# Attention scores in 32-row quadrants, each pair of products issued twice, in a fused Macaron block

## The chip, the cores and the metric

One core of one Trainium2 chip. The time is device microseconds of one execution of the whole kernel, as the median of several runs. A separate, profiled execution gave the trace.

## What is computed

The input is 8 sequences of 512 tokens with 128 features, float32. Three stages follow each other, each with a residual:

```python
x = x + 0.5 * ffn(layernorm(x))          # 8 experts, top 2, plus a shared expert, relu, 128 -> 512 -> 128
x = x + attention(layernorm(x))          # 16 heads of 8 features
x = x + 0.5 * ffn(layernorm(x))
```

with attention as

```python
Q, K, V = heads(x @ Wq + bq), heads(x @ Wk + bk), heads(x @ Wv + bv)
scores = einsum('bhqd,bhkd->bhqk', Q, K) / sqrt(8)
ctx = einsum('bhqk,bhkd->bhqd', softmax(scores), V)
return ctx @ Wo + bo
```

## The kernel before

The kernel is written for five engines by hand, each with its own program and semaphores. A first stage routes the tokens and computes the shared expert, a second runs 23 blocks of 512 sorted rows through the experts (`pe_blocks`, `pool_blocks`, `sp_blocks`), then comes attention (`pe_attention` and its fellows), then the feed-forward stage again.

**Precision by stacking.** A query or key is split in a high and a low part, each exact in the fast float32 format. Per head 24 rows are stacked, 3 x 8: for q high, high, low, for k low, high, high. One product over these 24 rows gives q times k to nearly full precision. SP moves the parts (`parts`) to stacks in DRAM and back (`stack`) as `q_st` and `k_st`. Four heads make one of four groups (G = 4, R = 4). In `q_st` the four heads of a group lie below one another, 96 rows, then 8 rows for the negated maxima of the scores in two parts, then 24 rows of zeros. In `k_st` each head has a 128-row tile of its own, with its 24 rows at the same place, ones at its two rows of maxima, and zeros elsewhere, so that a product over 128 rows takes only its head. POOL fills these zeros during the first expert stage (L810), SP writes the ones (L1263).

**Two kinds of scores.** `scores` (L923) computes 128 queries by 512 keys per entry; DVE takes the negated maximum over the keys of two such banks at once (L1089). The maxima are split, transposed on PE (L968), copied by DVE (L1119) and put into `q_st` by SP (L1228). `scores_t` (L934) then computes 128 keys by 512 queries with the maxima already subtracted, ACT takes the exponential (L1026), and `context` (L946) multiplies with the values: four heads at once, each in a 32-column strip of the array with its own 32 partitions of the output, float32 in two instructions per head.

**The order.** A round is one sequence, 64 steps = 4 groups x 4 blocks of keys x 4 heads; twelve rounds run from -2 to 9, most of them with helpers of neighbouring sequences. `scores_t` belongs to the sequence of the round, `scores` run 32 steps ahead (`entry_ahead`). Step s has, on PE in this order: the transposed product of s, the scores, at every step with s % 4 = 1 the context of the four steps before, and at the steps of a table one helper product:

```python
        MISC = {2: ("logit", -2, 0), 6: ("nmaxT", 0, 1), 10: ("turn", -1, G - 1), 14: ("ctxT", -1, 0),
                18: ("o", -1, 0), 22: ("nmaxT", 0, 2), 26: ("turn", 0, 0), 28: ("v", 1, 0), 31: ("xT", 2, 0),
                35: ("q", 2, 0), 39: ("nmaxT", 0, 3), 43: ("turn", 0, 1), 46: ("k", 2, 0), 50: ("count", -2, 0),
                54: ("nmaxT", 1, 0), 58: ("turn", 0, 2), 62: ("rT", -1, 0)}
```

In this text the product of a step with s % 4 = 2 is called the third transposed product, that of 3 the fourth, of 0 the first and of 1 the second, so that context comes right after the second. A transposed product waits until the exponential two steps before it is done (two banks), a score until DVE has read the pair two before (four banks), the context until its four exponentials are done. Before the change the scores are spread over the steps: one at s % 4 = 0, none at 1, one at 2, two at 3, and DVE's maxima stand at s % 4 = 3 and 0. For a projection ("q", "k") ACT adds the bias and rounds (L1051, L1063), and DVE subtracts (L1141), waiting for it in its own order.

**Other queues.** Ahead of everything SP loads the inputs, writes a 64 KB block of zeros (L1286) for `q_st`, and the 1820 KB of empty rows (L1288); POOL's first scatter of sorted rows (L772) waits for both by `pads_in`. POOL also scatters the experts' results (L795), and the first load of attention (`sp_pick`, L863) waits for the last of these.

## Time and profile before

| | us |
|---|---|
| median of 3 runs | 1118.27 |
| lowest and highest | 1114.38, 1118.54 |
| the profiled execution | 1123.19 |
| its span, first to last instruction | 1121.4 |

The profiled execution is 4.9 us over the median. Its page gives PE 959.7 us of busy time (86%), DVE 850.1 (76%), ACT 706.3 (63%), POOL 440.6 (39%), and a mean granted TensorE clock of 0.932 of full. A row of PE's timeline has the start of the first of its instructions, the time to the end of the last, and their number; starts of neighbouring rows tell the pace, while the durations of neighbours overlap. PEld is the loading of weights.

### The profile page before, as it was taken

The page shows a single profiled execution, that of the slowest core. Times are in us where ns is not written, and L with a number is a line of the kernel's source. Part 1 is how long each engine was busy: PE and PEld are TensorE (multiplying, and loading weights), DVE is VectorE, ACT ScalarE, POOL GpSimd, SP SyncE. Part 2 cuts the span into 40 slices and gives each one's busy share as a digit, 9 for nine tenths or more (in the row PEclk, how much of TensorE's full clock was granted, in tenths as well). Part 3 has the DMA queues.
Part 4 walks back from the last instruction along what each step waited for, and adds up shares of the span by engine and source line. Part 5 has one row for each costly group of instructions (what it writes and reads, how often), then busy time and mean ns, then how long its engine had stood idle before and what let it go on. Part 6 is the DMA issues. An engine that isn't in the chain of part 4 may idle for free. (4 is left out here: it accounts for less than half of the span.)

```text
span 1121.4 us, 19017 instructions
## 1 busy us (share of the span) xinstructions
PE 959.7 (86%) x4864; PEld 622.4 (55%) x4864; DVE 850.1 (76%) x1941; ACT 706.3 (63%) x1232; POOL 440.6 (39%) x443
## 2 busy tenths in 40 slices
PE   2789599999327899999999899999997579999986
PEld 2667377777213444455454545555543467777764
DVE  5867589999236778788787778878872569999868
ACT  0456478888211566666666566667665368888884
POOL 2777348888710000101302013130303616888840
PEclk9989789999756999999999899999999689999998
DMA  6113434454123213131413113131100344555325
GB/s 178 49 46 128 119 104 150 151 157 145 45 69 106 80 35 110 35 96 33 129 35 102 46 35 114 32 110 34 54 3 20 112 121 137 152 161 162 105 84 172
DMA packets 86883, 105.33 MB, mean 94 GB/s; under 512 B 14552, under 2 KB 52568, under 8 KB 86808
## 3 DMA queue, kind: packets, MB, share of 16 engines
q1 hardware_dynamic: 76824, 83.90, 25.2%
q0 software_dynamic: 9984, 20.60, 5.4%
q8 instruction: 27, 0.44, 0.2%
q14 instruction: 48, 0.39, 0.1%
HBM read 62.41 MB, written 41.45 MB: 93 GB/s over the span
## 5 line engine op out<-in xcount | busy, mean ns | idle before, releaser
L1026 ACT ACTIVATE sb_probs<-banks 128x512 f32<-128x512 f32 x512 | 289.3, 598 | 166.0 <-PE banks L934 156.4
L1089 DVE TENSOR_REDUCE sb_nmax<-banks 128x2 f32<-128x1024 f32 x256 | 305.5, 1218 | 28.6 <-PE banks L923 23.2
L934 PE MATMUL banks<-sb_xb,sb_xT 128*128 128x512 f32 x512 | 235.4, 462 | 8.3 <-ACT sb_probs L1026 6.9
L795 POOL DMA_INDIRECT expert_rows<-sb_y_rows,sb_result_i x184 | 196.8, 1070 | 50.3 <-issue 49.9
L923 PE MATMUL banks<-sb_xT,sb_xb 128*128 128x512 f32 x512 | 197.8, 426 | 20.5 <-DVE sb_nmax L1089 19.5
L706 DVE TENSOR_TENSOR sb_h_lo<-banks,sb_h_hi 128x512 fp32r<-128x512 f32 x248 | 165.4, 686 | 44.9 <-ACT sb_h_hi L409 44.2
L934 PEld LDWEIGHTS banks<-sb_xb,sb_xT 128*128 128x128 f32 x512 | 97.0, 190 | 154.5 <-ACT sb_probs L1026 137.3
L409 ACT ACTIVATE sb_h_hi<-banks 128x512 fp32r<-128x512 f32 x248 | 148.7, 599 | 13.7 <-PE banks L296 1.8
L470 POOL TENSOR_SCALAR sb_vare<-sb_mv 128x4 f32<-128x4 f32 x24 | 5.6, 232 | 354.6 <-DVE sb_mv L463 354.4
L946 PE MATMUL banks<-sb_probs,sb_v_st 128*32 128x512 f32 x1024 | 137.1, 607 | 6.1 <-ACT sb_ctx_raw L1031 3.9
L403 ACT ACTIVATE banks<-banks,sb_b_col 128x512 f32<-128x512 f32 x184 | 122.5, 666 | 30.7 <-PE banks L296 19.6
L923 PEld LDWEIGHTS banks<-sb_xT,sb_xb 128*128 128x128 f32 x512 | 100.4, 198 | 56.4 <-DVE sb_nmax L1089 35.6
L772 POOL DMA_INDIRECT sorted_rows<-sb_y_rows,sb_row_i x64 | 62.4, 976 | 97.6 <-DVE sb_row_i L541 80.4
L294 PE MATMUL banks<-sb_xb,sb_w_hi 128*128 128x512 f32 x184 | 85.7, 466 | 11.0 <-DVE sb_w_lo L690 5.5
L786 POOL TENSOR_TENSOR sb_w_lo<-sb_w_raw,sb_w_hi 128x512 fp32r<-128x512 f32 x46 | 59.8, 1300 | 57.8 <-DVE sb_w_hi L696 57.1
L295 PE MATMUL banks<-sb_xb,sb_w_hi 128*128 128x512 f32 x184 | 74.5, 405 | 0.0
L296 PE MATMUL banks<-sb_xb,sb_w_lo 128*128 128x512 f32 x184 | 74.1, 403 | 0.0
L772 POOL DMA_INDIRECT sorted_rows<-sb_xn,sb_row_i x64 | 62.8, 982 | 27.8 <-issue 17.9
L294 PE MATMUL banks<-sb_h_hi,sb_w_hi 128*128 128x512 f32 x184 | 73.2, 398 | 0.1
L296 PE MATMUL banks<-sb_h_hi,sb_w_lo 128*128 128x512 f32 x184 | 73.0, 397 | 0.0
L295 PE MATMUL banks<-sb_h_lo,sb_w_hi 128*128 128x512 f32 x184 | 72.3, 393 | 0.0
L403 ACT ACTIVATE banks<-banks,sb_bs_col 128x512 f32<-128x512 f32 x64 | 42.4, 662 | 25.4 <-PE banks L296 24.6
(169 smaller groups left out, 1536.9 us busy)
## 6 DMA issues: line engine op xcount, KB each, us to landing
sb_w_raw<-in_L_ffn_W_dram SPq DMA_DIRECT2D x92, 256.0 KB
sb_x_rows<-sorted_rows SPq DMA_DIRECT2D x46, 260.0 KB
sb_picked<-expert_rows SPq DMA_DIRECT2D x16, 512.0 KB, 4.7
sb_xb<-q_stacks SPq DMA_DIRECT2D x32, 192.0 KB
sb_xT<-k_stacks SPq DMA_DIRECT2D x128, 48.0 KB
sorted_rows<-sb_no_tokens SPq DMA_DIRECT2D x16, 260.0 KB, 2.5
q_stacks<-sb_qk_hi SPq DMA_DIRECT2D x14, 256.0 KB
k_stacks<-sb_qk_hi SPq DMA_DIRECT2D x14, 256.0 KB
```

Source lines behind the costliest of these rows:

```text
L294: pe.matmul(o, wh, xh, start=first, stop=False)
L295: pe.matmul(o, wh, xl, start=False, stop=False)
L296: return pe.matmul(o, wl, xh, start=False, stop=last)
L403: act.activation(bank[:, H_BANK + c, :], bank[:, H_BANK + c, :], ACT.Relu, bias=bias)\
L409: act.activation(h_hi[:, c, :], bank[:, H_BANK + c, :], ACT.Copy).then_inc(s["h_hi"], 1)
L706: dve.tensor_tensor(h_lo[:, c, :], bank[:, H_BANK + c, :], h_hi[:, c, :].bitcast(F32), ALU.subtract)\
L795: pool.indirect_dma_start(ys, bass.IndirectOffsetOnAxis(ap=result_i[:, par, j:j + 1], axis=0), y_rows[:, par, j, 0:D], None).then_inc(s["s ...
L923: mm = pe.matmul(bank[:, S_BANK + j % 4, :], q_st[:, g, qt * P:(qt + 1) * P], k_st[:, g, r, :], start=True, stop=True)
L934: pe.matmul(bank[:, ST_BANK + s % 2, :], k_st[:, g, r, kt * P:(kt + 1) * P], q_st[:, g, :], start=True, stop=True).then_inc(at["st_ps"], 1)
L946: mm = pe.matmul(heads(bank, r, RP)[:, CTX_BANK, :], v_st[:, par, kt, g * R + r, :], probs[:, (R * q + r) % RING, :], start=kt == 0, stop= ...
L1026: act.activation(probs[:, s % RING, :], bank[:, ST_BANK + s % 2, :], ACT.Exp).then_inc(at["probs"], 1)
L1089: dve.tensor_reduce(nmax[:, g % 2, r - 1:r + 1, qt], bank[:, slot2:slot2 + 2, :], AX.X, ALU.max, negate=True).then_inc(at["s_read"], 1)
```

## The change

The stacks of a group now have 32 rows per head, both for q and for k: 24 rows of parts, 2 for the maxima (in k: ones), 6 unused. Head r of the group lies in partitions 32 r to 32 r + 31 of both, so `scores` is a product over 24 rows and `scores_t` one over 26, each in its own 32-row quadrant. `k_st` is a quarter of its size; the fills on POOL and the constants that SP copied in are gone, and the padding rows of the four DRAM stacks are written at the start, 256 KB each, before the empty rows. SP loads a group's stacks in two DMAs of 256 KB instead of six, and puts the maxima in with four DMAs instead of one.

The scores move as well: all four products of a pair stand at each odd step s, behind its transposed product: entries s, s - 1, s, s - 1, thus each twice into the same bank, with a signal to DVE by the second issue of each. The entry s is in the same quadrant as the transposed product ahead of it. DVE takes the maxima of the pair at the odd steps, before the step's helper copy.

```diff
@@ -87,9 +87,8 @@
     ys = nc.dram_tensor("expert_rows", (TOP * T + 2 * BLK + 1, D), F32, kind="Internal").ap()
     HK = 3 * HD
-    q_dram, k_dram = [[nc.dram_tensor(f"{n}_stacks_{par}", (H, HK, SEQ), F32, kind="Internal").ap()
+    q_dram, k_dram = [[nc.dram_tensor(f"{n}_stacks_{par}", (H, RP, SEQ), F32, kind="Internal").ap()
                        for par in range(2)] for n in ("q", "k")]
-    zero_dram = nc.dram_tensor("zeros", (P - R * HK, SEQ), F32, kind="Internal").ap()
     ctx = ExitStack()
     with ctx:
@@ -165,9 +164,10 @@
         q_st = xb
-        k_st = xT[:, :, :].rearrange("p (g r) n -> p g r n", r=R)
-        MAX_ROW = R * HK
+        k_st = xT[:, 0:G, :]
+        HM = HK + 2
         v_st = sb("v_st", [P, 2, QT, G * R, RP])
         qk_hi = sb("qk_hi", [P, 2, SEQ], F32R); qk_lo = sb("qk_lo", [P, 2, SEQ], F32R)
         xnT = sb("xnT", [P, SEQ])
@@ -800,19 +800,11 @@
                     w2(k, par)
                 if exists(k - 3, count):
                     send(k - 3, 1 - par, half - 2 + par)
-                if s is ex[0] and isinstance(k, int) and k < count:
-
-                    if k == 0:
-                        pool.wait_ge(sh[0]["h_ps"], FC * NSH)
-                    if 2 <= k < count - 2:
-                        return
-                    g = k if k < 2 else k - count + 4
-                    pool.memset(k_st[:, g, :, :].bitcast(F32), 0.0).then_inc(at["init"], 1)
-
-                    if g == 1:
+                if s is ex[0] and isinstance(k, int):
+                    if k == 1:
                         pool.memset(v_st[:, :, :, :, :], 0.0).then_inc(at["init"], 1)
-                    if g == 3:
-                        pool.wait_ge(at["init"], 4)
+                    if k == 2:
+                        pool.wait_ge(at["init"], 1)
                         pool.memset(v_st[:, :, :, :, HD], 1.0).then_inc(at["init"], 1)
             steps(pool, 0, count + 3, 4, LOOP_END, body)
@@ -913,26 +905,26 @@
             return ap[RP * r:RP * r + rows]
         def pe_attention(pe):
-            def scores(b, j):
+            def scores(b, j, again):
                 g, qt, r = j // (QT * R), j // R % QT, j % R
-                if j % (QT * R) == 0:
-                    pe.wait_ge(stack_in[g % 2], 16 * (R + 2) * (G // 2 * b + g // 2 + 1))
-                if j % 2 == 0:
+                if j % (QT * R) == 1 and not again:
+                    pe.wait_ge(stack_in[g % 2], 16 * 2 * (G // 2 * b + g // 2 + 1))
+                if j % 2 and not again:
                     wait(pe, at["s_read"], STEPS // 2 * b + j // 2 - 1)
-                mm = pe.matmul(bank[:, S_BANK + j % 4, :], q_st[:, g, qt * P:(qt + 1) * P], k_st[:, g, r, :],
-                               start=True, stop=True)
-                if j % 2:
+                mm = pe.matmul(bank[:, S_BANK + j % 4, :], heads(q_st, r, HK)[:, g, qt * P:(qt + 1) * P],
+                               heads(k_st, r, HK)[:, g, :], start=True, stop=True)
+                if again:
                     mm.then_inc(at["s_ps"], 1)
             def scores_t(b, s):
                 g, kt, r = s // (QT * R), s // R % QT, s % R
                 if s % (QT * R) == 0:
-                    pe.wait_ge(nmax_in[g % 2], 16 * (G // 2 * b + g // 2 + 1))
+                    pe.wait_ge(nmax_in[g % 2], 16 * R * (G // 2 * b + g // 2 + 1))
                 wait(pe, at["probs"], STEPS * b + s - 1)
-                pe.matmul(bank[:, ST_BANK + s % 2, :], k_st[:, g, r, kt * P:(kt + 1) * P],
-                          q_st[:, g, :], start=True, stop=True).then_inc(at["st_ps"], 1)
+                pe.matmul(bank[:, ST_BANK + s % 2, :], heads(k_st, r, HM)[:, g, kt * P:(kt + 1) * P],
+                          heads(q_st, r, HM)[:, g, :], start=True, stop=True).then_inc(at["st_ps"], 1)
             def context(b, par, q):
@@ -1000,10 +992,12 @@
                         scores_t(t, s)
-                    for j in {0: (s - 1,), 1: (), 2: (s - 2,), 3: (s - 2, s - 1)}[s % 4]:
+                    for j, again in ((s, False), (s - 1, False), (s, True), (s - 1, True)) if s % 2 else ():
                         ahead, of = entry_ahead(t, j)
                         if exists(ahead, BATCH):
-                            scores(ahead, of)
+                            scores(ahead, of, again)
                     if s == 1 and exists(t - 1, BATCH):
                         context(t - 1, 1 - par, G * QT - 1)
                     if s % R == 1 and s > R and exists(t, BATCH):
@@ -1084,7 +1076,7 @@
             def maxima(b, j):
                 g, qt, r = j // (QT * R), j // R % QT, j % R
-                dve.wait_ge(at["s_ps"], STEPS // 2 * b + j // 2 + 1)
+                dve.wait_ge(at["s_ps"], STEPS * b + j + 1)
                 slot2 = S_BANK + j % 4 - 1
                 dve.tensor_reduce(nmax[:, g % 2, r - 1:r + 1, qt], bank[:, slot2:slot2 + 2, :],
                                   AX.X, ALU.max, negate=True).then_inc(at["s_read"], 1)
@@ -1115,7 +1107,7 @@
                     n = G * b + g
                     dve.wait_ge(at["nmaxT_ps"], n + 1)
-                    wait(dve, nmax_in[1 - g % 2], 16 * (G // 2 * b + (g + 1) // 2))
+                    wait(dve, nmax_in[1 - g % 2], 16 * R * (G // 2 * b + (g + 1) // 2))
                     dve.tensor_copy(nmaxT[:, :], m[0:2 * R * QT, 0:P]).then_inc(at["nmaxT"], 1)
                 elif what == "turn":
                     n = G * b + g
@@ -1169,8 +1161,8 @@
                             dve_top(dve, rt[1], t - 2, None, xr[:, par, :, :], TOP_AT.index(s) + 1)
                         if s in PLACE_AT:
                             dve_place(dve, rt[1], t - 2, None, PLACE_AT.index(s) + 1)
-                    if s % 4 in (0, 3):
-                        j = s - 1 if s % 4 == 0 else s - 2
+                    if s % 2:
+                        j = s
                         ahead, of = entry_ahead(t, j)
                         if exists(ahead, BATCH):
                             maxima(ahead, of)
@@ -1211,22 +1203,18 @@
                     sp.wait_ge(at["st_ps"], STEPS * (b - 1) + QT * R * (g + 1))
                     alone(sp)
                 elif g >= 2:
-                    sp.wait_ge(at["s_ps"], QT * R // 2 * (g - 2) + 1)
-                sp.dma_start(q_st[0:MAX_ROW, g, :].bitcast(F32),
-                             q_dram[par][R * g:R * (g + 1)].rearrange("r x n -> (r x) n")).then_inc(stack_in[g % 2], 16)
-                sp.dma_start(q_st[MAX_ROW:P, g, :].bitcast(F32),
-                             zero_dram)\
-                  .then_inc(stack_in[g % 2], 16)
-                for r in range(R):
-                    sp.dma_start(k_st[HK * r:HK * (r + 1), g, r, :].bitcast(F32), k_dram[par][R * g + r])\
+                    sp.wait_ge(at["s_ps"], QT * R * (g - 2) + 1)
+                for st, of in ((q_st, q_dram), (k_st, k_dram)):
+                    sp.dma_start(st[:, g, :].bitcast(F32), of[par][R * g:R * (g + 1)].rearrange("r x n -> (r x) n"))\
                       .then_inc(stack_in[g % 2], 16)
             def maxima(b, g):
                 n = G * b + g
                 sp.wait_ge(at["nmaxT"], n + 1)
                 alone(sp)
-                sp.dma_start(q_st[MAX_ROW:MAX_ROW + 2 * R, g, :].bitcast(F32), nmaxT[:, :].bitcast(F32))\
-                  .then_inc(nmax_in[g % 2], 16)
+                for r in range(R):
+                    sp.dma_start(q_st[RP * r + HK:RP * r + HM, g, :].bitcast(F32),
+                                 nmaxT[2 * QT * r:2 * QT * (r + 1), :].bitcast(F32)).then_inc(nmax_in[g % 2], 16)
             def parts(b, par, first=0, last=G):
@@ -1257,11 +1245,6 @@
             for b in range(2):
                 sp_pick(sp, 0, b, b)
-            sp.wait_ge(at["init"], G + 2)
-            for r in range(R):
-                row = MAX_ROW + 2 * r
-                sp.dma_start(k_st[row:row + 2, :, r, :].bitcast(F32), probs[0:2 * G, 4, :])\
-                  .then_inc(stack_const, 16)
             steps(sp, FIRST_ROUND, ROUNDS, LOOP[0], LOOP[1], round_)
@@ -1282,13 +1265,15 @@
             assert len(loads) == LOADS
             for to, of in loads:
                 sp.dma_start(to, of, allow_slow_non_contiguous=True).then_inc(const_in, 16)
-            sp.wait_ge(dve_const, 1)
-            sp.dma_start(zero_dram, probs[MAX_ROW:P, 0, :]).then_inc(pads_in, 16)
+            sp.wait_ge(dve_const, 2)
+            for par in range(2):
+                for of, value in ((q_dram, 0), (k_dram, 4)):
+                    sp.dma_start(of[par][:, HK:RP, :], probs[:, value, :]).then_inc(pads_in, 16)
             sp.wait_ge(pool_const, POOL_CONSTS)
             sp.dma_start(xs[PAD:ROWS, :].rearrange("(b p s) d -> p b (s d)", b=PAD_BLOCKS, p=P),
                          no_tokens[:, :, :].rearrange("p s d -> p (s d)").unsqueeze(1).to_broadcast([P, PAD_BLOCKS, SUB * W]))\
               .then_inc(pads_in, 16)
-            sp.wait_ge(pads_in, 32)
+            sp.wait_ge(pads_in, 16 * PADS)
             sp_blocks(sp, ex[0], 0, NEX)
             sp_attention(sp)
             sp_blocks(sp, ex[1], 1, NEX)
```

On PE, in the middle of a round, this is how two blocks of context stand with the small transpose (L968) between the third and the fourth transposed product. Before (L946 context, L934 transposed products, L923 scores):

```order
L946 MATMUL banks<-sb_probs,sb_v_st 32x512 [waits ctx_raw_att,probs_att]
L946 MATMUL banks<-sb_probs,sb_v_st 32x512 x3
L934 MATMUL banks<-sb_xb,sb_xT 128x512 [waits probs_att]
L923 MATMUL banks<-sb_xT,sb_xb 128x512 [waits s_read_att]
L934 MATMUL banks<-sb_xb,sb_xT 128x512 [waits probs_att]
L923 MATMUL banks<-sb_xT,sb_xb 128x512
L923 MATMUL banks<-sb_xT,sb_xb 128x512 [waits s_read_att]
L968 MATMUL banks<-sb_ident,sb_nmax_parts 32x128 [waits nmax_parts_att,q_att]
L934 MATMUL banks<-sb_xb,sb_xT 128x512 [waits probs_att]
L923 MATMUL banks<-sb_xT,sb_xb 128x512
L934 MATMUL banks<-sb_xb,sb_xT 128x512 [waits probs_att]
L946 MATMUL banks<-sb_probs,sb_v_st 32x512 [waits probs_att]
```

And now (L938 context, L926 transposed products, L915 scores, L960 the small transpose):

```order
L938 MATMUL banks<-sb_probs,sb_v_st 32x512 [waits ctx_raw_att,probs_att]
L938 MATMUL banks<-sb_probs,sb_v_st 32x512 x3
L926 MATMUL banks<-sb_xb,sb_xT 128x512 [waits probs_att] x2
L915 MATMUL banks<-sb_xT,sb_xb 128x512 [waits s_read_att]
L915 MATMUL banks<-sb_xT,sb_xb 128x512 x3
L960 MATMUL banks<-sb_ident,sb_nmax_parts 32x128 [waits nmax_parts_att,q_att]
L926 MATMUL banks<-sb_xb,sb_xT 128x512 [waits probs_att] x2
L915 MATMUL banks<-sb_xT,sb_xb 128x512 [waits s_read_att]
L915 MATMUL banks<-sb_xT,sb_xb 128x512 x3
L938 MATMUL banks<-sb_probs,sb_v_st 32x512 [waits probs_att]
```

The two scores of the even entries have left the gaps between the transposed products; four score products stand in one piece behind the fourth and four behind the second, these last directly ahead of the context.

On SP, between the maxima of one group and of the next (L1228 maxima, L1215, L1217 and L1221 the stacks), before:

```order
L1228 DMA sb_xb<-sb_nmaxT 8x4x128
L1215 DMA sb_xb<-q_stacks 96x512
L1217 DMA sb_xb<-zeros 32x512
L1221 DMA sb_xT<-k_stacks 24x512 x4
L1228 DMA sb_xb<-sb_nmaxT 8x4x128
```

And now (L1216 maxima, L1208 the stacks):

```order
L1216 DMA sb_xb<-sb_nmaxT 2x4x128 x4
L1208 DMA sb_xb<-q_stacks 128x512
L1208 DMA sb_xT<-k_stacks 128x512
L1216 DMA sb_xb<-sb_nmaxT 2x4x128 x4
```

Six stack DMAs have become two, one DMA of maxima has become four.

## Rows read from the trace of the kernel before

**Rows 1.** The groups of instructions by line, 365 to 834 us: busy us, mean ns | idle before, releasers
```profile
L1089 DVE TENSOR_REDUCE sb_nmax<-banks 128x2 f32<-128x1024 f32 x241 | 287.8, 1218 | 24.9 <-PE banks L923 19.7 <-issue 4.3
L1026 ACT ACTIVATE sb_probs<-banks 128x512 f32<-128x512 f32 x481 | 272.1, 598 | 159.1 <-PE banks L934 150.0 <-issue 5.7
...
L923 PE MATMUL banks<-sb_xT,sb_xb 128*128 128x512 f32 x481 | 179.0, 407 | 12.6 <-DVE sb_nmax L1089 12.2
L946 PE MATMUL banks<-sb_probs,sb_v_st 128*32 128x512 f32 x952 | 127.5, 607 | 5.0 <-ACT sb_ctx_raw L1031 3.9
L923 PEld LDWEIGHTS banks<-sb_xT,sb_xb 128*128 128x128 f32 x481 | 92.1, 192 | 38.0 <-DVE sb_nmax L1089 23.7 <-issue 4.7
```

**Rows 2.** Busy time in the stretch 365 to 834 us (us, busy and count per engine, granted clock, DMA)
```profile
365.00:834.00 469.00, 445.36 (x2415) 237.97 (x2414) 376.88 (x745) 308.60 (x560) 65.08 (x75) 0.98 0.22 64
```

**Rows 3.** PE's timeline, one period in mid attention: start us, us, engine, line, tiles, count
```profile
446.71 1.07 PE L946 MATMUL banks<-sb_probs,sb_v_st 128*32 128x512 f32 x8
447.71 0.50 PE L934 MATMUL banks<-sb_xb,sb_xT 128*128 128x512 f32 x1
...
448.30 0.48 PE L934 MATMUL banks<-sb_xb,sb_xT 128*128 128x512 f32 x1
448.62 0.63 PE L923 MATMUL banks<-sb_xT,sb_xb 128*128 128x512 f32 x2
449.08 0.40 PE L934 MATMUL banks<-sb_xb,sb_xT 128*128 128x512 f32 x1
449.32 0.39 PE L923 MATMUL banks<-sb_xT,sb_xb 128*128 128x512 f32 x1
449.55 0.42 PE L934 MATMUL banks<-sb_xb,sb_xT 128*128 128x512 f32 x1
449.90 1.06 PE L946 MATMUL banks<-sb_probs,sb_v_st 128*32 128x512 f32 x8
...
451.47 0.60 PE L973 MATMUL banks<-sb_ident,sb_ctx_raw 128*128 128x128 f32 x4
451.82 0.48 PE L934 MATMUL banks<-sb_xb,sb_xT 128*128 128x512 f32 x1
```

**Rows 4.** The timeline of the last round, where no scores are left
```profile
840.38 1.06 PE L946 MATMUL banks<-sb_probs,sb_v_st 128*32 128x512 f32 x8
...
841.37 0.73 PE L934 MATMUL banks<-sb_xb,sb_xT 128*128 128x512 f32 x2
...
841.91 2.28 ACT L1026 ACTIVATE sb_probs<-banks 128x512 f32<-128x512 f32 x4 [0.82 <-PE banks L934]
...
843.48 1.06 PE L946 MATMUL banks<-sb_probs,sb_v_st 128*32 128x512 f32 x8
```

**Rows 5.** The lines of transposed products and of scores, first and last start
```profile
L934 PE MATMUL banks<-sb_xb,sb_xT x512: 387/477/799, 364.8 to 858.1; 128*128 128x512 f32 x171
...
L923 PE MATMUL banks<-sb_xT,sb_xb x512: 387/396/1415, 337.3 to 833.5; 128*128 128x512 f32 x171
```

**Rows 6.** The timeline around a projection's rounding: DVE, then PE
```profile
536.36 0.69 DVE L1141 TENSOR_TENSOR sb_qk_lo<-banks,sb_qk_hi 128x512 fp32r<-128x512 f32 x1 [2.22 <-ACT sb_qk_hi L1063]
...
538.49 0.50 PE L923 MATMUL banks<-sb_xT,sb_xb 128*128 128x512 f32 x1 [0.68 <-DVE sb_nmax L1089]
```

**Rows 7.** POOL's timeline at the end of the first expert stage
```profile
290.31 1.82 POOL L810 MEMSET sb_xT<- 128x2048 f32 x1
...
306.37 0.96 POOL L795 DMA_INDIRECT expert_rows<-sb_y_rows,sb_result_i  x1 [0.30 <-issue]
```

**Rows 8.** POOL's timeline at the start, and the DMA issues to landing
```profile
25.45 1.23 POOL L772 DMA_INDIRECT sorted_rows<-sb_xn,sb_row_i  x1 [9.12 <-DMA sorted_rows<-sb_no_tokens]
...
sorted_rows<-sb_no_tokens SPq DMA_DIRECT2D x1, 1820.0 KB, 8.6
...
zeros<-sb_probs SPq DMA_DIRECT2D x1, 64.0 KB, 4.2
```

**Rows 9.** SP's timeline at the entry to attention
```profile
334.12 1.61 SPq L1221 DMA_DIRECT2D sb_xT<-k_stacks  x4
```

More of the change, by code:

```diff
@@ L209, in macaron @@
         nmax_in = sem2("nmax_in")
-        qk_out = sem("qk_out"); stack_const = sem("stack_const")
+        qk_out = sem("qk_out")
         stack_in = sem2("stack_in")
@@ L767, in pool_scatter @@
             if f == 0 and b == 0:
-                pool.wait_ge(pads_in, 32)
+                pool.wait_ge(pads_in, 16 * PADS)
             pool.wait_ge(s["rows"], b + 1)
@@ L1012, in round_ @@
                         misc(t, par, s)
-            pe.wait_ge(stack_const, 16 * STACK_CONSTS)
             pe.wait_ge(ex[0]["rows"], 2 * NEX)
@@ L1019, in macaron @@
         QK_PARTS = 2 * 3
-        STACK_CONSTS = R
         def act_attention(act):
@@ L1360, in _ @@
             act.wait_ge(dve_const, DVE_CONSTS)
-            act.wait_ge(at["init"], G + 2)
+            act.wait_ge(at["init"], 2)
             act_attention(act)
@@ L1384 @@
 DVE_CONSTS = 10
+PADS = 5
 _INS = ["L0_attn_x", "L0_attn_Wq", "L0_attn_bq", "L0_attn_Wk", "L0_attn_bk", "L0_attn_Wv", "L0_attn_bv",
```

## The prediction

> **What bounds the kernel now.** I read first the groups of instructions by line in the attention stage, 365 to 834 us. No engine is full by itself: DVE's maxima take 287.8 us of 469, ACT's exponentials 272.1, and ACT sits idle for 150.0 us waiting for PE's transposed scores, while PE waits for DVE's reading of a score bank at most 12.2 + 23.7 us [rows 1]. PE shows 445.36 busy us of 469 at a granted clock of 0.98 [rows 2], but that is not throughput. The pace comes from the order in which one in-order engine meets the exponentials.
>
> So I read PE's timeline, from one block of context products (L946) to the next; one such block per four steps, called a period here. With the scores in it: context starts at 446.71, the third transposed product at 447.71, the first at 449.08, the second at 449.55, context again at 449.90, thus 3.19 us; products of one kind of array shape follow each other every 0.23 us, and the change from a full-array product to the 32-column context costs 0.35, that is 0.12 more [rows 3]. Late in the last round no untransposed scores are left. There the period is still 3.10 us: context 840.38, third transposed product 0.99 later, ACT starts on it 0.54 later, two exponentials of 0.57, then 0.43 from the second transposed product to context at 843.48 [rows 4]. Hence two limits lie almost on each other. One is this **ring** context, transposed product, two exponentials, transposed product, context, 3.10 us, in which the scores take no part as long as they stand in the wait for the exponentials. The other is PE's own sum, 3.19 us, to which each helper product (transpose, projection, routing) adds its length: with four transposes of 0.35 us between third and fourth (451.47 to 451.82) the same sum is 3.5 [rows 3].
>
> The transposed products run from 364.8 to 858.1 us and the scores to 833.5 [rows 5]: 480 steps, 120 periods, in 469 us or 3.91 us each. The rest above 3.19 is helpers, and waits for DVE such as the one where DVE stood 2.22 us for ACT's rounding of the projection and PE then 0.68 us for DVE [rows 6].
>
> **The change, term by term.** *Scores.* 512 products over 128 rows become 1024 over 24 rows each. The four of a pair now stand together behind the odd transposed product. Of quadrants, the trace before shows nothing; the nearest row is the context, whose products, four per block in two instructions each, use four column strips: 952 instructions of 607 ns mean would be 578 us in series and took 127.5 us of busy time [rows 1]. So strips do run at once, weights included, and I take it that the two row strips of a pair do too. Each pass over the pair then costs 0.23 us, two passes 0.46, against 0.46 for two scores now: on PE's sum no change. The bounds are 0.23 (a second pass hidden) and 0.92 (four in series). The Trainium skill (TensorE: Matmul & The Clock Gate, Part 3) says the same of both directions, with starts about 4 ns apart; by it a pair's pass would be 0.234 us and the sum would stay.
>
> The place matters more. The pair after the step's second transposed product stands between it and the context, which is in the ring: 3.10 + 0.46 = 3.56 us. The pair after the fourth product stands in the wait for exponentials and costs nothing; if that cover went, 0.46 more. Against that, PE's own sum no longer decides: where a helper stands after the third product, it delays the fourth, and a fourth product later than the end of the third's exponential delays the ring. The fourth's exponential starts 1.00 + 0.23 + 0.12 + m + 0.12 + 0.50 = 1.97 + m after context, the third's ends at 1.00 + 0.54 + 0.57 = 2.11, so a helper of length m adds m - 0.14. The two 0.12 are changes of array shape which the helpers, full-array, did not cost before: the scores and their neighbours are now row strips. The table of helpers puts nine longer ones per round at this place: 3.56 + m - 0.14 = 3.42 + m, against 3.17 + m before (3.19 less the little transpose in it), +0.25 each. Three are the single small transpose: 3.56 against 3.19, +0.37. Four periods have theirs elsewhere, where the slack of about 0.4 us takes them: 0. A round gains 9 x 0.25 + 3 x 0.37 = 3.4 us, 7.5 rounds 25 us. The cost of a shape change could be nothing or twice 0.12: 9 x 0.24 x 7.5 = 16 us less or more.
>
> *DVE's maxima.* Two clumped reductions per four steps become one behind each odd step, 1.22 us each, and a bank pair is read before a helper's copy is waited for, not after. Part of the 35.9 us of waits (a ceiling, the two columns may cover the same time [rows 1]) goes. Between none and all, I take a quarter, 9 us, as the two projections per round remain ACT's work and DVE still waits for them; what is late next is the ring. Attention: 25 - 9 = **+16 us**.
>
> *POOL.* Four zero fills of 1.82 us go. The last two stand in a gapless run of scatters whose last begins at 306.37 and on which the attention's start waits [rows 7]: -3.7 us. The first two and the moved fills of the values lie early, beside expert work: 0. Bounds -7.3 and 0.
>
> *The start.* In place of 64 KB, 1 MB of padding rows is written ahead of the 1820 KB block that POOL's first scatter waits for (9.12 us, until 25.45), and POOL then scatters without a gap up to the experts. Landing took 4.2 us for 64 KB and 8.6 us for 1820 [rows 8], 2.5 us per MB, so 960 KB more are 2.4 us, and three issues more 1.4; they overlap in part: **+2.9**, between 1.4 and 5.3.
>
> *Stack loads.* SP issues two DMAs per group instead of six; the four for k take 1.61 us [rows 9]. At the entry to attention PE waits for the first group: -1.5. Later ones have 16 steps of cover: 0. The negated maxima go out in four DMAs instead of one, some 1.5 us more on SP, needed ten steps later: 0, and if they came late, SP's queue would hold the next stack too. Vanished constants of k wait behind nothing: 0.
>
> Sum: 16 - 3.7 + 2.9 - 1.5 = +13.7 us on the profiled execution's 1123.2, so 1136.9; that execution is 0.4% above the median of 1118.3, so **1132 us**. Half a per cent, 5.6 us, is about what a measurement of this kernel tells from no change.
>
> **Rivals.** *Faster: the waits go.* If the evened maxima free PE of all 35.9 us, attention is 25 - 36 = -11, and with half of the shape changes free another -8: 1118.3 - 19 - 2.3 = **1097 us**. It decides when the mean period falls under 3.88 us. For it: in its order DVE reads each pair before it waits for ACT, and a period with a small helper took 3.19 us already where DVE was not late [rows 3]. Against: the ring's 3.56 is a floor under every period.
>
> *No overlap.* If row strips run in series, four scores cost 0.92, the ring is 3.10 + 0.92 = 4.02 and PE's sum 3.19 + 0.92 = 4.11 + helpers, against 3.19 + helpers: 0.9 x 120 = +108 us, some **1225 us**. Against it stand the column strips. This is also the case where the instruction does not become a quadrant product at all.
>
> *Loads do not hide.* Weight loads of 192 ns run under the full-array product ahead: otherwise 0.23 us pitch, with 0.19 of loading, could not be [rows 1, 3]. Should a strip's second weights wait until that strip's running product is through, each of two hand-overs in the ring takes 0.19 longer, 0.38 x 120 = 46 us on top: 1132 + 46 = **1178 us**. The Trainium skill (TensorE: Matmul & The Clock Gate, Part 3) has this rule, that a load passes a running product only in another row group. By that rule the time would be this rival's; the trace disagrees for the full array, the quadrants are not shown.
>
> *The clock falls.* PE keeps 0.98 to 1.00 in attention [rows 2]; at half of it every product doubles, the ring grows by about 0.87 (context) + 0.42 (two transposed) + 0.46 = 1.75 us a period, 210 us in 120: some **1342 us**. PE will not be idle longer than now, so I give little.
>
> **How the numbers follow.** The forecast's case, overlap with the scores in the ring and 1124 to 1164 us, has 0.48; as high as 1164 with double shape changes and no wait gone (+48 - 2). The same mechanism landing within half a per cent, 1113 to 1124, has 0.15. The faster rival 0.20. Loads not hidden 0.07, no overlap 0.07, clock 0.03. Slower is 0.48 + 0.17 = 0.65. The range 1100 to 1185 leaves out the last two rivals and the lower half of the faster one.
>
> **What would show it.** Right: pairs of L915 start at once and pass in 0.23; the second product of a step and context lie 0.9 us apart rather than 0.35 to 0.43; periods with only the small transpose are 3.5 to 3.6; PE's waits for maxima under 30 us; last scatter of the experts 3.7 us earlier relative to their start; first scatter at 28 to 29 us. Wrong: starts of a pair 0.2 us or more apart, a mean period under 3.88, the clock under 0.9 in 400 to 800 us, or waits of L926 for the four small DMAs.

## The result, and the profile after

The changed kernel takes 1454.47 us (median of 4 runs, 1445.94 to 1457.78), the kernel before 1118.4 beside it: 1.3001 times, 95% interval 1.2933 to 1.3069. The forecast was 1132 us and at most 1185. The case that came true is the rival to which I gave 3 in 100: **the clock falls**, and it costs more than I had priced it.

The first thing to look at is the page's row of the granted clock, in 40 slices of the changed kernel's span:

```profile
PEclk9997999955555555555555555555555556999998
```

Outside attention it is about as before, inside it stands at 0.5. In numbers, busy time of PE, PEld, DVE, ACT and POOL, the clock, the DMA share and GB/s, by stretch of the changed kernel:

```profile
374.00:380.00 6.00, 6.00 (x25) 2.64 (x25) 3.92 (x5) 2.60 (x5) 0.00 (x0) 0.50 0.01 3
380.00:386.00 6.00, 6.00 (x25) 2.45 (x21) 3.42 (x7) 2.70 (x6) 0.00 (x0) 0.50 0.21 57
...
500.00:700.00 200.00, 200.00 (x732) 87.08 (x729) 100.41 (x202) 79.19 (x142) 14.75 (x17) 0.50 0.14 43
...
900.00:1100.00 200.00, 200.00 (x749) 86.98 (x747) 99.22 (x194) 78.21 (x140) 20.89 (x24) 0.50 0.11 33
```

The same view of the kernel before:

```profile
374.00:380.00 6.00, 6.00 (x30) 2.98 (x28) 5.17 (x9) 3.96 (x7) 0.00 (x0) 0.84 0.02 5
380.00:386.00 6.00, 5.92 (x32) 3.04 (x32) 5.66 (x11) 4.21 (x10) 0.00 (x0) 1.00 0.25 77
```

PE is never idle in these 400 us, and the clock is 0.50, 1.2 GHz; before, it had 0.98 with PE idle for 24 of 469 us [rows 2]. So idleness is not the reason. From 374 to 380 us PE is busy for 6.00 of 6.00 us in both kernels, and in one the clock rises while in the other it stays at 0.50. (From 366 to 374 us, with PE idle for 3.0 of 8 us before the change and 2.4 after it, the clock had been 0.91 and 0.50.)

The groups of instructions by line, 358 to 1150 us, beside [rows 1]:

```profile
L915 PE MATMUL banks<-sb_xT,sb_xb 24*128 24x512 f32 x962 | 340.5, 650 | 6.1 <-DVE sb_nmax L1081 6.1
L1081 DVE TENSOR_REDUCE sb_nmax<-banks 128x2 f32<-128x1024 f32 x241 | 294.7, 1223 | 191.2 <-PE banks L915 190.4
L1018 ACT ACTIVATE sb_probs<-banks 128x512 f32<-128x512 f32 x478 | 271.8, 597 | 449.2 <-PE banks L926 446.7
L926 PE MATMUL banks<-sb_xb,sb_xT 26*128 26x512 f32 x480 | 271.4, 786 | 2.5 <-issue 2.0 <-ACT sb_probs L1018 0.5
L938 PE MATMUL banks<-sb_probs,sb_v_st 128*32 128x512 f32 x952 | 229.4, 1058 | 1.3 <-ACT sb_probs L1018 1.3
```

DVE and ACT do the same work in the same time as before, and now both wait for PE. PE waits for next to nobody: 9.9 us before these three lines in 792. The products are long ones, context 1058 ns for 607.

One period with the small transpose, PE's timeline of the changed kernel, beside [rows 3]:

```profile
601.46 1.94 PE L938 MATMUL banks<-sb_probs,sb_v_st 128*32 128x512 f32 x8
603.33 0.79 PE L926 MATMUL banks<-sb_xb,sb_xT 26*128 26x512 f32 x1
604.05 0.40 PE L960 MATMUL banks<-sb_ident,sb_nmax_parts 128*32 128x128 f32 x1
604.37 0.79 PE L926 MATMUL banks<-sb_xb,sb_xT 26*128 26x512 f32 x1
...
605.86 0.79 PE L926 MATMUL banks<-sb_xb,sb_xT 26*128 26x512 f32 x1
605.94 1.55 PE L915 MATMUL banks<-sb_xT,sb_xb 24*128 24x512 f32 x4
607.43 1.94 PE L938 MATMUL banks<-sb_probs,sb_v_st 128*32 128x512 f32 x8
```

5.97 us, for 3.19: 1.87 for the context, 0.72 for a transposed product with a change of array shape behind it, 0.32 for the transpose, 1.49, and 1.57 from the second transposed product to the context. No exponential is waited for: PE's own sum sets the pace.

The lines' first and last starts, beside [rows 5]:

```profile
L915 PE MATMUL banks<-sb_xT,sb_xb x1024: 383/623/792, 333.2 to 1150.3; 24*128 24x512 f32 x171
...
L926 PE MATMUL banks<-sb_xb,sb_xT x512: 489/791/792, 357.8 to 1189.5; 26*128 26x512 f32 x171
```

Where the 334.6 us between the two spans (1121.4 and 1456.0) lie: up to the first transposed product -7.0 (357.8 for 364.8); from there to the last score, the 120 periods, 792.5 for 468.7, +323.8, or 6.60 us a period for 3.91; the last round, which has no scores, 39.2 for 24.6, +14.6; the rest +3.2.

For one stretch of 6 us the changed kernel does get 2.4 GHz:

```profile
1101.00:1107.00 6.00, 5.49 (x40) 3.12 (x37) 3.94 (x7) 3.36 (x7) 0.61 (x1) 1.00 0.30 99
```

and there PE's timeline reads

```profile
1101.79 0.50 PE L926 MATMUL banks<-sb_xb,sb_xT 26*128 26x512 f32 x1 [0.29 <-ACT sb_probs L1018]
1101.89 0.85 PE L915 MATMUL banks<-sb_xT,sb_xb 24*128 24x512 f32 x4
1102.68 1.06 PE L938 MATMUL banks<-sb_probs,sb_v_st 128*32 128x512 f32 x8
```

From the second transposed product to the context it is 0.89 us, where the forecast wanted 0.9, and PE waits for the exponential as the ring says. The mechanism that I forecast is there, in a stretch that has the clock it was computed for; from 1108 us on the clock is 0.50 again.

### The profile page after: what moved, and what is told of

The parts are those of the page before. It is cut to its first block and busy times, and to the rows that moved or that the text cites. A ratio compares the mean times of both kernels' runs of the same rounds, so it can differ in the third digit from the quotient of the medians.

```text
span 1456.0 us, 20006 instructions
## 1 busy us (share of the span) xinstructions
PE 1311.5 (90%) x5376; PEld 726.8 (50%) x5376; DVE 868.2 (60%) x1941; ACT 711.5 (49%) x1232; POOL 432.5 (30%) x439
## 5 line engine op out<-in xcount | busy, mean ns | idle before, releaser
L1081 DVE TENSOR_REDUCE sb_nmax<-banks 128x2 f32<-128x1024 f32 x256 | 312.5, 1223 | 196.8 <-PE banks L915 195.9
L915 PE MATMUL banks<-sb_xT,sb_xb 24*128 24x512 f32 x1024 | 355.5, 651 | 11.9 <-DVE sb_nmax L1081 11.9
L926 PE MATMUL banks<-sb_xb,sb_xT 26*128 26x512 f32 x512 | 289.1, 786 | 6.1 <-ACT sb_probs L1018 4.1
L926 PEld LDWEIGHTS banks<-sb_xb,sb_xT 26*128 26x128 f32 x512 | 110.6, 281 | 315.9 <-issue 237.3
L938 PE MATMUL banks<-sb_probs,sb_v_st 128*32 128x512 f32 x1024 | 246.8, 1058 | 2.0 <-ACT sb_probs L1018 2.0
L915 PEld LDWEIGHTS banks<-sb_xT,sb_xb 24*128 24x128 f32 x1024 | 191.9, 316 | 38.0 <-DVE sb_nmax L1081 21.5
L938 PEld LDWEIGHTS banks<-sb_probs,sb_v_st 128*32 128x32 f32 x1024 | 25.8, 140 | 83.0 <-ACT sb_probs L1018 71.2
```

Source lines behind the costliest of these rows:

```text
L915: mm = pe.matmul(bank[:, S_BANK + j % 4, :], heads(q_st, r, HK)[:, g, qt * P:(qt + 1) * P], heads(k_st, r, HK)[:, g, :], start=True, stop= ...
L926: pe.matmul(bank[:, ST_BANK + s % 2, :], heads(k_st, r, HM)[:, g, kt * P:(kt + 1) * P], heads(q_st, r, HM)[:, g, :], start=True, stop=True ...
L938: mm = pe.matmul(heads(bank, r, RP)[:, CTX_BANK, :], v_st[:, par, kt, g * R + r, :], probs[:, (R * q + r) % RING, :], start=kt == 0, stop= ...
L1081: dve.tensor_reduce(nmax[:, g % 2, r - 1:r + 1, qt], bank[:, slot2:slot2 + 2, :], AX.X, ALU.max, negate=True).then_inc(at["s_read"], 1)
```

## The experiments

In the expectations, theory A is that products over few rows of the array don't hold 2.4 GHz, however gapless they are. Its rivals: the doubled products, their clumped place, the changes of array shape, and quadrants as such, whatever stands beside them. Where an issue is followed by a second one into the same bank, the second overwrites it, so the outputs stay those of the reference. (In e8 and e9, below, sums and denominators grow alike.)

**The parts of the change, one by one.** Four kernels. In the first the first issue of each score goes over all 128 rows:

```diff
-                mm = pe.matmul(bank[:, S_BANK + j % 4, :], heads(q_st, r, HK)[:, g, qt * P:(qt + 1) * P],
-                               heads(k_st, r, HK)[:, g, :], start=True, stop=True)
+                if again:
...
+                else:
+                    mm = pe.matmul(bank[:, S_BANK + j % 4, :], q_st[:, g, qt * P:(qt + 1) * P],
+                                   k_st[:, g, :], start=True, stop=True)
```

> The changed kernel, but the first issue of each score runs over all 128 rows (the sum of four heads, overwritten by the second issue, which stays a 24-row product). Theory A, few rows at work do not hold TensorE's high clock: the clock in attention returns to 0.95 or more, the ring is 3.10 + 0.46 (two full products) + 0.12 (shape) + 0.23 = 3.9 us, total 1130 to 1165 us. Theory B, the order does it (clumps behind the waits for exponentials): the order is the same, so the clock stays at 0.5 and the time rises over 1454 us, to about 1500.

The second is the changed kernel without the second issue (in all of these kernels the waits and signals follow the edit):

```diff
-                    for j, again in ((s, False), (s - 1, False), (s, True), (s - 1, True)) if s % 2 else ():
+                    for j, again in ((s, False), (s - 1, False)) if s % 2 else ():
```

> The changed kernel without the second issue, 512 quadrant scores in place of 1024. Theory A: even fewer columns at few rows, clock at 0.5 throughout attention; one pass of 0.43 us less in each of 120 periods, 1454 - 51 = about 1400 us. Theory C, the doubling itself brings the clock down: clock at 0.95 or more and 1090 to 1120 us.

The third and fourth are the kernel before, with its stacks and its products over 128 rows, in the new order, each pair twice and once:

```diff
-                    for j in {0: (s - 1,), 1: (), 2: (s - 2,), 3: (s - 2, s - 1)}[s % 4]:
+                    for j, again in ((s, False), (s - 1, False), (s, True), (s - 1, True)) if s % 2 else ():
```

> The kernel before, with full 128-row products, in the new order and with each pair issued twice. Theory A: clock 0.95 or more in attention; four scores in series are 0.92 us in the ring and on PE's sum, 0.8 to 0.95 us more per period, 1205 to 1235 us. Theory B: clock at 0.5 and 1600 us or more.

> The kernel before, with full 128-row products, in the new order, each score once. Theory A: clock 0.95 or more; the pair in the ring costs 0.46, 3.56 us against a mean of 3.91 with helpers; 1115 to 1140 us. Theory B: clock at 0.5, over 1300 us.

**Then** the kernel in which the transposed products too get a first issue over 128 rows, the one with quadrants in before's order, each score once, and the third kernel of above with its first issue in a 24-row quadrant. The first of them adds to the edit of e1

```diff
+                pe.matmul(bank[:, ST_BANK + s % 2, :], k_st[:, g, kt * P:(kt + 1) * P],
+                          q_st[:, g, :], start=True, stop=True)
```

> e1 and, besides, each transposed product issued twice: first over all 128 rows into the same bank, then in its quadrant. Theory A (few rows at work do not hold the clock; e1's mean clock of 0.84 is a share too small): now every place of the period has full products, the clock in attention is 0.95 or more; the ring is 3.10 + 0.46 + 0.12 + 0.23 + twice 0.35 = 4.6 us, total 1190 to 1250 us. Theory D, the changes of array shape, in which PE runs empty, let it fall: there are more of them than in e1, so a clock under 0.84 and over 1373 us.

The second is the changed kernel with

```diff
-                    for j, again in ((s, False), (s - 1, False), (s, True), (s - 1, True)) if s % 2 else ():
+                    for j in {0: (s - 1,), 1: (), 2: (s - 2,), 3: (s - 2, s - 1)}[s % 4]:
```

> Quadrant products, each score once, but in the order of the kernel before, spread over the steps. Theory A: clock at 0.5 through attention, 1360 to 1400 us, about e2's 1383. Theory B', quadrants and clumps are needed together: clock at 0.95 or more, 1095 to 1125 us.

The third is e3 with, for the first issue,

```diff
+                    mm = pe.matmul(bank[:, S_BANK + j % 4, :], heads(q_st, r, HK)[:, g, qt * P:(qt + 1) * P],
+                                   heads(k_st, r, HK)[:, g, r, :], start=True, stop=True)
```

> The kernel before (transposed products over 128 rows) in the new order, the first issue of each score in a 24-row quadrant (overwritten), the second over 128 rows: as many shape changes around the scores as in e1, but the transposed products have full rows. Theory A: clock 0.93 or more, ring 3.10 + 0.23 + 0.12 + 0.46 = 3.9 and the shape changes around it, 1180 to 1215 us. Theory D: clock well under 0.9 and over 1280 us.

Measured, beside the kernel before at 1119.1 and 1120.2 us; the clock is that of 400 to 800 us:

| kernel | us | ratio, 95% interval | clock |
|---|---|---|---|
| 128 rows, new order, once (e4) | 1139.61 | 1.0199, 1.0175 to 1.0224 | 0.99 |
| 128 rows, new order, twice (e3) | 1203.41 | 1.0755, 1.0732 to 1.0777 | 0.98 |
| quadrants, order of before, once (e6) | 1314.48 | 1.1724, 1.1698 to 1.1750 | 0.56 |
| quadrants, new order, once (e2) | 1382.84 | 1.2370, 1.2322 to 1.2418 | 0.53 |
| quadrants, new order, twice (the change) | 1454.47 | 1.3001, 1.2933 to 1.3069 | 0.50 |
| e3, first issue in a quadrant (e7) | 1254.03 | 1241.99 to 1264.60 us | 0.95 |
| the change, first issue over 128 rows (e1) | 1372.94 | 1333.88 to 1391.56 us | 0.78 |
| e1, the transposed products doubled too (e5) | 1967.59 | 1947.62 to 2008.35 us | 0.68 |

(The runs of e1, e5 and e7 scatter by 2 to 4%; their spread stands in place of a ratio. In e1 the time goes with the mean clock of the execution: 0.854 at 1333.88 us, 0.81 at 1391.56. In the slower kernels attention lasts far beyond 800 us; over all of it, 368 to 1629 us, e5 has a clock of 0.61.) The clocks of the kernel before and of e6 are read from these lines:

```profile
400.00:800.00 400.00, 379.71 (x2074) 202.15 (x2073) 321.83 (x646) 263.86 (x479) 54.54 (x64) 0.99 0.22 66
400.00:800.00 400.00, 378.20 (x1483) 136.37 (x1479) 236.85 (x457) 192.39 (x348) 39.94 (x47) 0.56 0.19 57
```

PE is idle for 20.3 and 21.8 us in them, about the same.

The first five lines take the change apart. With 128 rows the new order costs 20 us and the second issue 64, at an all but unchanged clock. Quadrants alone, in the old order and with no more products than before, cost 194 us, and it is they that bring the clock down; order and second issue then cost 68 and 72 more. (e6 also has the change's stacks, padding and fills; what the traces show of these is a few us, in the last points on the prediction below.) Doubling and clumping are excluded as the cause by e3, and as a condition of it by e6. Changes of array shape are excluded as the only one too: e7 has four more of them than e3 in each period and keeps 0.95.

Not all of it came out as expected. e2 and e4 did, or nearly, and e3 but for 1.6 us. e1 missed both numbers, with a clock of 0.78 for 0.95 and 1373 us for 1130 to 1165. e6 has the clock near its 0.50 and a time 46 us under the range; e7 has the clock and a time 39 us over it. For e5 the clock of 0.95 or more failed and the time is 1.6 times the 1250 us that the range ended at. Its timeline on PE shows where the time goes:

```profile
601.20 0.79 PE L932 MATMUL banks<-sb_xb,sb_xT 26*128 26x512 f32 x1
601.92 0.80 PE L930 MATMUL banks<-sb_xb,sb_xT 128*128 128x512 f32 x1
602.65 0.79 PE L932 MATMUL banks<-sb_xb,sb_xT 26*128 26x512 f32 x1
603.37 1.22 PE L919 MATMUL banks<-sb_xT,sb_xb 128*128 128x512 f32 x2
604.52 0.79 PE L916 MATMUL banks<-sb_xT,sb_xb 24*128 24x512 f32 x2
```

Each product that is followed by another shape takes 0.72 us. Where two of one shape follow each other it is 0.43, as in the kernel before in a stretch at 1.2 GHz (the clock of 618 to 628 us is 0.51):

```profile
625.95 0.63 PE L923 MATMUL banks<-sb_xT,sb_xb 128*128 128x512 f32 x1
626.38 0.63 PE L934 MATMUL banks<-sb_xb,sb_xT 128*128 128x512 f32 x1
```

The pair of L919 agrees: 1.15 for both, that is 0.43 + 0.72. So each change of shape costs 0.29 us, and the transposed quadrant products, each alone between two others, overlap nothing. That explains the time, not the clock: e5 has more products of full height than e1 and a lower clock. That the changes of shape, which break the full-height work into single products, keep the clock down fits this, but it is argued and not shown.

**More work, but of full height and without a change of shape.** That suggested the next test: let the context blocks, 128 rows over four column strips, be issued twice or three times in a run. If theory A holds the kernel gets faster with more work:

```diff
-                for r in range(R):
-                    mm = pe.matmul(heads(bank, r, RP)[:, CTX_BANK, :], v_st[:, par, kt, g * R + r, :],
-                                   probs[:, (R * q + r) % RING, :], start=kt == 0, stop=kt == QT - 1)
+                for i in range(2):
+                    for r in range(R):
+                        mm = pe.matmul(heads(bank, r, RP)[:, CTX_BANK, :], v_st[:, par, kt, g * R + r, :],
+                                       probs[:, (R * q + r) % RING, :], start=kt == 0 and i == 0,
+                                       stop=kt == QT - 1 and i == 1)
```

> The changed kernel with each block of context products issued twice into the same sums, numerators and denominators alike, so that more work of full height stands in a run without a further change of array shape. Theory A (too little of the array at work between the context blocks lets the clock fall): the clock comes part of the way back, above 0.6 over 400 to 800 us, and the time is between 1190 us (2.4 GHz throughout: ring 3.56 + 0.86 = 4.42 us a period, helpers beside it) and 1454, in spite of more work. Rival B (row quadrants as such bring 1.2 GHz, whatever stands beside them): clock 0.50 and one context block at 1.2 GHz, 1.7 us, more in each of 120 periods: 1454 + 205 = about 1660 us.

> As before, but three times each block of context products. Theory A: clock 0.9 or more in attention, period 3.56 + 1.72 + helpers = some 5.4 us, 1270 to 1330 us, so faster than the changed kernel although PE has three times the context work. Rival B: clock 0.50, 2 x 205 us more than the changed kernel: about 1865 us.

And, from the other side, the order and the transposed products of the kernel before with only the scores in quadrants (the stacks have the change's 32 rows per head, and each head a 128-row tile of `k_st` with zeros for the other heads):

```diff
-                mm = pe.matmul(bank[:, S_BANK + j % 4, :], q_st[:, g, qt * P:(qt + 1) * P], k_st[:, g, r, :],
+                mm = pe.matmul(bank[:, S_BANK + j % 4, :], heads(q_st, r, HK)[:, g, qt * P:(qt + 1) * P],
+                               heads(k_st, r, HK)[:, g, r, :], start=True, stop=True)
```

> Before's order of the work and each product issued once; only the 512 scores stand in quadrants of 24 rows, the transposed products go over 128 rows with zeros below and above their head's 26. Theory A: between the two kernels that differ from it, the one with both kinds in quadrants (1314 us, clock 0.50 in attention) and the kernel before (1119 us, 1.00): a clock that changes between its levels, 1140 to 1280 us. If the scores alone bring the clock down as both kinds do: 1300 us and 0.50. If scores in quadrants cost no clock: 1.00 and 1119 + 4 shape changes of 0.12 us in each of 120 periods, up to half of them hidden: 1130 to 1180 us.

With twice the context products: 1302.74 us, ratio 1.1640 (1.1583 to 1.1698), **152 us less than the changed kernel**, which it contains whole. With three times: 1404.23 us, 1.2546 (1.2498 to 1.2595), still 50 less. The windows of the kernel with twice the context, at the entry and in mid attention:

```profile
374.00:380.00 6.00, 5.79 (x39) 1.67 (x29) 3.07 (x5) 2.17 (x4) 0.00 (x0) 0.84 0.00 1
380.00:386.00 6.00, 5.48 (x39) 2.28 (x35) 3.68 (x8) 3.03 (x6) 0.00 (x0) 1.00 0.31 90
400.00:800.00 400.00, 382.44 (x2394) 162.39 (x2390) 241.81 (x468) 195.67 (x354) 40.51 (x47) 0.91 0.19 57
```

The clock now rises at the entry as it did before the change, 0.84 and 1.00 in the same two windows, and PE is idle for 18 us of 400 where the changed kernel had 3: less busy and at 0.91 of the full clock for 0.50. Quadrants as such don't bring 1.2 GHz: rival B wanted 0.50 and some 1660 us. PE's timeline has the ring to the hundredth:

```profile
566.60 1.92 PE L939 MATMUL banks<-sb_probs,sb_v_st 128*32 128x512 f32 x16
568.45 0.50 PE L926 MATMUL banks<-sb_xb,sb_xT 26*128 26x512 f32 x2
568.79 0.63 PE L915 MATMUL banks<-sb_xT,sb_xb 24*128 24x512 f32 x4
...
571.01 1.50 PE L939 MATMUL banks<-sb_probs,sb_v_st 128*32 128x512 f32 x12
```

566.60 to 571.01 is 4.41 us, for 3.56 + 0.86 = 4.42. Over three times the context my 1270 to 1330 us was too low by some 75: the clock was there (0.94 in 400 to 800 us), but a period lasts 6.2 us in the mean (transposed products from 352.2, scores to 1097.7), and I had taken 5.28 for the ring and 0.1 for helpers. Before the change helpers and waits already took 0.7 us over the ring's or PE's 3.2, and among quadrants their changes of shape come on top.

The kernel with transposed products over 128 rows and scores in quadrants: 1338.73 us (1320.48 to 1362.83), clock 0.83 in 400 to 800 us, for e6's 1314 and 0.56. (The expectation took e6's clock for 0.50.) The time lies above the range that I gave. The clock went up as theory A says, and the gain was eaten: scores and transposed products alternate in shape. At 2.4 GHz its PE reads

```profile
563.09 0.50 PE L934 MATMUL banks<-sb_xb,sb_xT 128*128 128x512 f32 x1
563.52 0.50 PE L923 MATMUL banks<-sb_xT,sb_xb 24*128 24x512 f32 x1
563.95 0.51 PE L934 MATMUL banks<-sb_xb,sb_xT 128*128 128x512 f32 x1
564.39 1.06 PE L946 MATMUL banks<-sb_probs,sb_v_st 128*32 128x512 f32 x8
```

0.43 us from product to product, where one shape alone goes at 0.23 [rows 3]: 0.20 us for each change of shape. This is not special to quadrants. The last step, from a transposed product over 128 rows to the context's column strips, takes 0.44 too, and in e7 a pair of full products takes 0.66 up to the context, 0.20 more than twice 0.23:

```profile
562.95 0.72 PE L924 MATMUL banks<-sb_xT,sb_xb 128*128 128x512 f32 x2
563.61 1.06 PE L950 MATMUL banks<-sb_probs,sb_v_st 128*32 128x512 f32 x8
```

**A part of the change by itself: the fills.** The kernel before, with POOL's last two zero fills moved to blocks 2 and 3:

```diff
-                    if 2 <= k < count - 2:
+                    if k > 3:
                         return
-                    g = k if k < 2 else k - count + 4
+                    g = k
```

> The kernel before, with POOL's third and fourth zero fill at the third and fourth expert block instead of the last two. If the last two fills delay the end of POOL's scatters by their 3.65 us, and attention with it, the time falls by 3 to 4 us, ratio 0.9965 to 0.9975. If POOL's gapless run only starts after them, nothing changes.

1119.78 us, ratio 1.0000 (0.9984 to 1.0015): the 3 to 4 us that I expected are not there. In its trace the last scatter is at 303.15 for 306.37 and the first transposed product at 361.5 for 364.8, as expected, and the last one at 852.3 for 858.1; the median doesn't show it. The two traces are no equal pair, as this one is of the fastest execution of its kernel (1115.38 us) and that of the kernel before is of one 4.9 us over its median. Where the 3 us are given back is open.

## Why the prediction was wrong, point by point

**The clock, the step that failed.** "PE will not be idle longer than now, so I give little": the premise held, PE is idle less than before, and the conclusion was false. The clock of the kernel before was carried by its scores and transposed products over 128 rows. With the same number of products at the same places and their rows cut to 24 and 26, it is 0.56 in 400 to 800 us (e6); with full-height context added to the very same quadrant work it is 0.91 (e8). The other runs agree in direction: against the kernel they add to, more full-height work raised the clock (e1 0.78 for 0.50, e10 0.83 for 0.56, three times the context 0.94 for 0.50), whatever PE's busy share. The exception is e5, 0.68 for e1's 0.78, where each piece of it came with changes of shape. The Trainium skill (TensorE: Matmul & The Clock Gate, "Why this matters for your kernels") advises to leave no idle gaps of PE between bursts of matmuls to keep the rate. This trace agrees with one half: before, PE waits 4.80 us for an exponential up to 620.66, and the clock, 1.00 in 612 to 618 us, is 0.51 in 618 to 628. It disagrees with the other: gapless is not enough here, 200.00 busy us of 200 at 0.50.

**Its price.** I had it at 1342 us, from the ring's growth of 1.75 us a period. The ring is not what decides at 1.2 GHz: its exponentials keep their length, and PE's own sum, which lay beside it at 3.19 us with all helpers on top, nearly doubles. 5.97 us in the period with the small transpose, 6.60 in the mean, +2.69 x 120 = 323 us for my 210. Where no helper stands in the way my 3.56 + 1.75 = 5.31 came near, 5.41, though PE waits for no exponential there either:

```profile
462.10 1.94 PE L938 MATMUL banks<-sb_probs,sb_v_st 128*32 128x512 f32 x8
...
467.50 1.94 PE L938 MATMUL banks<-sb_probs,sb_v_st 128*32 128x512 f32 x8
```

What I left out are the helpers, which also run at 1.2 GHz and with a change of shape on either side. A case that changes one engine's speed has to be priced on each limit anew, not on the one that bounds today.

**Overlap of the pair, passes of 0.23.** Right. The 0.89 us at 2.4 GHz from the second transposed product to the context hold two passes over the pair, 0.43 + 0.46; four scores in series would have made it 0.43 + 0.92 = 1.35. (The forecast's 578 us for strips in series was too much, as products in series overlap at their ends too: 952 at a pitch of 0.23 are 219 us, still more than the 127.5.)

**Weight loads hide.** Right: had each of the two hand-overs exposed a load, the 0.89 would have been 0.38 more. By the rule of the Trainium skill (TensorE: Matmul & The Clock Gate, Part 3), a load passes a running product only in another row group; the score after the transposed product is in its own row group, and the trace disagrees.

**The pair in the ring, 3.10 + 0.46.** Right, shown apart from the clock by e4, which has the pair ahead of the context over 128 rows. Most of its periods without a long helper last 3.56 us, as here:

```profile
582.77 1.06 PE L945 MATMUL banks<-sb_probs,sb_v_st 128*32 128x512 f32 x8
...
586.33 1.06 PE L945 MATMUL banks<-sb_probs,sb_v_st 128*32 128x512 f32 x8
```

With a turn of the context between third and fourth product its PE timeline is

```profile
562.72 1.06 PE L945 MATMUL banks<-sb_probs,sb_v_st 128*32 128x512 f32 x8
563.72 0.50 PE L933 MATMUL banks<-sb_xb,sb_xT 128*128 128x512 f32 x1
564.05 0.60 PE L972 MATMUL banks<-sb_ident,sb_ctx_raw 128*128 128x128 f32 x4
...
566.47 1.07 PE L945 MATMUL banks<-sb_probs,sb_v_st 128*32 128x512 f32 x8
```

3.75 us. The forecast's 3.42 + 0.35 = 3.77 is near it by luck, as it has two changes of shape of 0.12 that e4, with transposed products and helper of one shape, doesn't have. Without them the fourth's exponential could start 1.00 + 0.23 + 0.35 + 0.50 = 2.08 us after the context, before the third's ends at 2.11, and the period would stay at 3.56. So a helper there costs some 0.19 us more than the forecast's terms give; half of it is the step after the context, 0.33 us and not 0.23 (563.72 to 564.05). In the same way e4's +20 us can't be set beside the forecast's 25 less 9, for 16 of the 25 were changes of shape: order and waits alone were forecast at about nothing and cost 20.

**A change of array shape, 0.12.** Mis-sized: 0.20 at 2.4 GHz (e10, e7), 0.29 at 1.2 GHz (e5). The forecast read it from the last product ahead of a change alone, 449.55 to 449.90 for 0.23 [rows 3]. The first product behind one takes longer too, 447.71 to 448.04:

```profile
448.04 0.40 PE L923 MATMUL banks<-sb_xT,sb_xb 128*128 128x512 f32 x1
```

Had the clock held, this alone would have been some 0.08 x 2 x 9 x 7.5 = 11 us more. With twice the context, the 93 periods that lie wholly at 2.4 GHz average 4.90 us, taken from the starts of the context blocks; less the added 0.86 that is 4.04, for 3.91 before, 16 us in 120. These periods leave out the ones in which the clock fell, most of them at the same three places of a round. The changed kernel at 2.4 GHz would thus have come near the 1132 that I forecast, an estimate, as no run shows it.

**DVE's waits.** Moot: PE waits for maxima 6.1 us, under the 30 that I named, but because PE is slow and DVE now waits 190.4 us for PE.

**POOL's fills, -3.7.** Larger: the last scatter of the experts is at 302.87 for 306.37 though the stage began 2.3 us later (SP's expert loads 119.46 for 117.16), so 5.8 us, between my bounds. The fills moved in p1 gave 3.2 of it; the rest would be the first two, which I costed at nothing. In p1's median time nothing of it is left, so this counts for the trace, not for the time. **The start, +2.9**: first scatter 27.97 for 25.45, +2.5:

```profile
27.97 1.24 POOL L772 DMA_INDIRECT sorted_rows<-sb_xn,sb_row_i  x1 [11.70 <-DMA sorted_rows<-sb_no_tokens]
...
302.87 0.96 POOL L795 DMA_INDIRECT expert_rows<-sb_y_rows,sb_result_i  x1 [0.30 <-issue]
```

**Stack loads, -1.5.** Larger, -3.5: after the scatters' end the first transposed product comes 54.9 us later, for 58.4. SP issues the first group's stacks in 0.34 and 0.43 us, for 0.36, 0.43 and the 1.61 of [rows 9], so issue alone explains 1.6 of it; the rest I have not taken apart. The rows of PE's waits show none for the four small DMAs of the maxima.

**Open.** What exactly the chip looks at when it grants the clock. The experiments give the direction, products of full height in runs without a change of shape, but not whether their amount or the length of such a run decides: e10, with one context block and four transposed products over 128 rows in a period, has 0.83, and e8, with two context blocks and nothing else of full height but helpers, 0.91. Why single stretches at 2.4 GHz occur, as at 1101 us in the changed kernel behind four transposes over 128 rows much like those at 1092.82 that brought none, the traces don't show.

## What to carry to other kernels

Before products are cut to row quadrants in a kernel that PE paces, ask which products hold its clock at 2.4 GHz today; if they are the ones that get cut, price the whole stage at 1.2 GHz, on PE's own sum as well as on the chain that bounds now. Read the granted clock before busy shares: PE busy for 100% at 0.50 is little more than half of what 95% at 0.98 gives. Quadrants can win only where several products then run at once instead of in series; here each pair ran together but was issued twice, so that nothing could be won at all.

## What the hardware showed that I had not expected

- More work, less time: the changed kernel with each context block issued twice takes 1302.74 us, for 1454.47.
- Gapless PE work that stays at 1.2 GHz: twice 200.00 us of 200 busy, clock 0.50.
- A product of 512 columns alone between two of another array shape takes 0.43 us for 0.23 at 2.4 GHz, and 0.72 for 0.43 at 1.2 GHz. The kernel with most such changes is the slowest of these runs, 1967.59 us.
